# Expert weights spread over partitions by DMA in place of 32-row matmuls, and bias products in four row groups

**Profile.** The page is one execution under the profiler, slowest core; times in us unless marked ns, Lnnn a source line. Parts: engine busy times, 40 slices in busy tenths (PEclk is TensorE's granted clock), DMA queues, the critical chain, the costliest instruction groups (busy, mean ns, idle before and its releaser), DMA issues.

```text
span 1555.7 us, 21148 instructions
## 1 busy us (share of the span) xinstructions
PE 1448.6 (93%) x6904; PEld 1139.1 (73%) x6904; DVE 894.8 (58%) x1983; ACT 514.8 (33%) x1150; POOL 226.8 (15%) x242
## 2 busy tenths in 40 slices
PE   7889989889988579999999999999999999999996
PEld 5668767767776457777777777776777777777775
DVE  5766576476576577745555444546454556544555
ACT  2772683385295122122112112222112212212221
POOL 2222122031122279600000000000000000000000
PEclk9999999999999789999999999999999999999998
DMA  7704723550750133100020000011000003000001
GB/s 255 194 19 125 229 62 89 195 136 27 227 165 1 44 101 90 60 1 1 1 96 15 1 0 1 1 68 42 1 0 1 0 1 107 17 0 1 1 0 41
DMA packets 41310, 94.02 MB, mean 60 GB/s; under 512 B 4944, under 2 KB 10832, under 8 KB 38768
## 3 DMA queue, kind: packets, MB, share of 16 engines
q1 hardware_dynamic: 41200, 92.68, 19.4%
HBM read 61.21 MB, written 31.46 MB: 60 GB/s over the span
## 4 chain that ended last, share of the span: by engine, by line
PE 58%; DVE 5%; issue 1%; ACT 1%; DMA 0%; POOL 0%; SPq 0%; DVEq 0%; ACTq 0%; POOLq 0%
PE acc L1326 22%; PE ring L1248 21%; PE ring L1308 12%; PE ring L1290 1%; PE ring L1347 1%; PE acc L1375 0%; DVE stats L1510 0%; DVE h_hi L1439 0%; DVE h_lo L1440 0%; DVE stage L1508 0%; PE acc L1336 0%; ACT h L1227 0%; DVE g_lo L1461 0%; DVE h L1454 0%; PE ring L1368 0%
## 5 line engine op out<-in xcount | busy, mean ns | idle before, releaser
L1235 ACT ACTIVATE ring<-ring,b_sw 128x512 f32<-128x512 f32 x128 | 84.1, 661 | 401.8 <-PE ring L1308 401.7
L1248 PE MATMUL ring<-x_parts_hi,w_up_hi 128*128 128x512 f32 x512 | 201.8, 394 | 0.0
L1248 PE MATMUL ring<-x_parts_lo,w_up_hi 128*128 128x512 f32 x512 | 200.3, 391 | 0.0
L1248 PE MATMUL ring<-x_parts_hi,w_up_lo 128*128 128x512 f32 x512 | 200.3, 391 | 0.0
L1227 ACT ACTIVATE h<-ring,b_up 128x512 f32<-128x512 f32 x128 | 88.0, 689 | 252.3 <-PE ring L1248 224.2
L1448 DVE TENSOR_TENSOR h<-h,ring 128x512 f32<-128x512 f32 x96 | 61.7, 684 | 159.7 <-PE ring L1290 159.7
L476 ACT ACTIVATE a_probs<-a_probs,a_ntop 128x512 f32<-128x512 f32 (+3 forms) x256 | 140.6, 552 | 32.0 <-DVE a_ntop L813 22.7
L809 DVE CUSTOM_DVE_ANT_0 a_probs<-a_s,a_dist 128x512 f32<-128x512 f32 (+3 forms) x256 | 110.3, 487 | 60.0 <-PE a_s L663 52.5
L1439 DVE CAST h_hi<-h 128x512 fp32r<-128x512 f32 x128 | 63.2, 493 | 133.9 <-ACT h L1227 128.3
L1454 DVE TENSOR_TENSOR h<-h,ring 128x512 f32<-128x512 f32 x128 | 87.5, 683 | 83.8 <-ACT ring L1235 83.7
L1202 POOL TENSOR_SCALAR rstd<-mv 128x1 f32<-128x1 f32 x16 | 4.2, 264 | 889.1 <-DVE mv L1512 889.1
(11 more groups left out here) (234 smaller groups left out, 2825.4 us busy)
## 6 DMA issues: line engine op xcount, KB each, us to landing
qk_parts<-a_nat SPq DMA_DIRECT2D x32, 512.0 KB, 3.0
a_stack_q<-qk_parts SPq DMA_DIRECT2D x48, 256.0 KB, 5.0
a_stack_k<-qk_parts SPq DMA_DIRECT2D x48, 256.0 KB, 6.4
a_probs_t<-in_xt SPq DMA_DIRECT2D x4, 1024.0 KB, 4.8
a_x<-in_x SPq DMA_DIRECT2D x4, 1024.0 KB, 8.4
x_rows<-a_x SPq DMA_DIRECT2D x16, 256.0 KB, 6.2
stage<-x_rows SPq DMA_DIRECT2D x14, 256.0 KB, 2.9
out_rows<-stage SPq DMA_DIRECT2D x14, 256.0 KB, 2.0
```

Source lines behind the costliest of these rows:

```text
L1235: act.activation(z[:], z[:], ACT.Silu, bias=b_sw[:, sw_of(u), m:m + 1]).then_inc(s_silu, 1)
L1248: mm = pe.matmul(out, lhs, rhs, start=(n == 0), stop=(n == len(pairs) - 1))
```

**Timings so far.**

| what | value |
|---|---|
| time, median of 3 (lowest to highest) | 1555.91 us (1554.56 to 1560.43) |
| the profiled execution: its span | 1555.7 us |
| mean granted TensorE clock | 0.971 |
| TensorE matmul busy, share of the span | 1448.6 us, 93% |
| VectorE, ScalarE, GpSimd busy | 894.8, 514.8, 226.8 us |
| broadcast matmuls (L1290) | 48, 494 ns median |
| bias matmuls (L1336) | 32, 392 ns median |

**Computes.**

```python
for j in range(C):
    gate = xt @ Wg[j] + bg[j]
    _, ids = jax.lax.top_k(gate, K)
    in_top = jax.nn.one_hot(ids, NE).sum(-2) > 0
    w = jax.nn.softmax(jnp.where(in_top, gate, -jnp.inf), axis=-1)
    h = jnp.einsum('th,nhe->nte', xt, Wup) + bup[:, None, :]
    h = jax.nn.silu(jnp.einsum('nte,nef->ntf', h, Wsw) + bsw[:, None, :]) * h
    eo = jnp.einsum('nte,neh->nth', h, Wdn) + bdn[:, None, :]
    out = jnp.einsum('nth,tn->th', eo, w[:, :N])
    sh = (xt @ Wsu + bsu).reshape(-1, S, E)
    sh = _swiglu(sh, Wsa, bsa)
    out = out + sh.reshape(-1, S * E) @ Wsd + bsd
    xt = res + out
```

**Patch.** The six weight rows in full float32 go from one copy of the transposed weights (`w_rows`) to DRAM, and from there each row is loaded to all 128 partitions, into one of three tiles `wb`; VectorE multiplies h by such a tile, and no longer by a bank. The broadcast matmuls and their selectors go, and the ring has four slots a unit. The weights by token are laid out four times (128 columns for 32), so that after the transposition each group of 32 partitions has a copy, and each of the four bias matmuls reads its own group.

```diff
-        rows = sb("rows", [64, N * P], F32R)
-        wt = sb("wt", [64, S], F32R)
+        rows = sb("rows", [P, H], F32R)
+        wt = sb("wt", [P, S], F32R)
+        wb = sb("wb", [P, WB, S])
...
-            for what in ("h0", "h1", *(("wb",) if u >= SH else ()), "z0", "z1"):
+            for what in ("h0", "h1", "z0", "z1"):
...
             for n, (_, src, k) in enumerate(pieces):
                 if n == STAGES:
-                    sp.dma_start(h[32:64, 1, :], io["b_out"]).then_inc(s_bout, 16)
+                    sp.dma_start(h[:, 1, :], io["b_out"]).then_inc(s_bout, 16)
                 if n >= STAGES:
                     wait_split(sp, n - STAGES + 1)
                 sp.dma_start(piece(n), src).then_inc(s_staged[n % STAGES], 16)
             wait_split(sp, len(pieces))
 
+            def spread_weights(i, j):
+
+                n = i * C + j
+                apart(sp, s_wt, n + 1, s_passed["sp"])
+                sp.dma_start(wb_dram, w_rows[24:24 + N, :]).then_inc(s_wbout, 16)
+                apart(sp, s_wbout, 16 * n + 16, s_passed["sp"])
+                for e in range(N):
+                    if e >= WB:
+                        apart(sp, s_hw, ET * (n * N + e - WB + 1), s_passed["sp"])
+                    sp.dma_start(wb[:, e % WB, :], wb_dram[e:e + 1, :].to_broadcast([P, S])
+                                 ).then_inc(s_wb[e % WB], 16)
+
             def chunk(i, e, last):
 
+                for j in range(C):
+                    spread_weights(i, j)
                 if not last:
...
-                            act.activation(wt[0:32, :], bank("wt")[0:32, :], ACT.Copy)
-                            act.activation(wt[32:64, :], bank("wt")[0:32, :], ACT.Copy).then_inc(s_wt, 1)
+                            act.activation(wt[:], bank("wt")[:], ACT.Copy)
+                            act.activation(w_rows, bank("wt")[0:32, :], ACT.Copy).then_inc(s_wt, 1)
...
-                    def broadcast(u):
-                        free(SLOT["wb", u] - len(ring))
-                        if u == SH:
-                            pe.wait_ge(s_wt, i * C + j + 1)
-                        pe.matmul(bank(("wb", u))[:], rows[0:32, (u - SH) * P:(u - SH + 1) * P], wt[0:32, :],
-                                  start=True, stop=True).then_inc(s_slot, 1)
...
                     def out_bias():
                         for m in range(KT):
+                            own = slice(32 * m, 32 * (m + 1))
                             if j == 0:
-                                lhs, rhs = rows[32:64, m * P:(m + 1) * P], wt[32:64, :]
+                                lhs, rhs = rows[own, m * P:(m + 1) * P], wt[own, :]
                             else:
-                                lhs, rhs = wt[32:64, m * P:(m + 1) * P], rows[32:64, 0:H]
+                                lhs, rhs = wt[own, m * P:(m + 1) * P], rows[own, :]
                             pe.matmul(acc[m][:], lhs, rhs, start=False, stop=True).then_inc(s_acc, 1)
...
-                        if u >= SH:
-                            broadcast(u)
                         sw(u)
...
-                                mm = pe.transpose(bank("wt")[0:32, t * P:(t + 1) * P], gw[:, t, :],
+                                mm = pe.transpose(bank("wt")[:, t * P:(t + 1) * P], gw[:, t, :],
                                                   ident[:].bitcast(F32))
...
                 if u >= SH:
-                    dve.wait_ge(s_slot, filled(i, j, ("wb", u)))
+
+                    e = u - SH
+                    dve.wait_ge(s_wb[e % WB], 16 * ((i * C + j) * (N // WB) + e // WB + 1))
                     for m in range(ET):
-                        ins = dve.tensor_tensor(h[:, m, :], h[:, m, :], bank(("wb", u))[:], ALU.mult)
-                        if m == ET - 1:
-                            ins.then_inc(s_wb, 1)
-                    dve.wait_ge(s_wb, (i * C + j) * N + u - SH + 1)
+                        dve.tensor_tensor(h[:, m, :], h[:, m, :], wb[:, e % WB, :], ALU.mult).then_inc(s_hw, 1)
+                    dve.wait_ge(s_hw, ET * ((i * C + j) * N + u - SH + 1))
...
-                link(dve.tensor_copy(gw[:, :, 0:NE].bitcast(F32R), ex[:]))
-                link(dve.tensor_tensor(gw[:, :, NE:2 * NE], ex[:], gw[:, :, 0:NE], ALU.subtract))
-                dve.tensor_copy(gw[:, :, 16:32], gw[:, :, 0:16]).then_inc(s_gw, 1)
+                own = lambda a: a.rearrange("p t (g n) -> p t g n", g=1).to_broadcast([P, TT, KT, NE])
+                parts = gw[:].rearrange("p t (g n) -> p t g n", g=KT)
+                link(dve.tensor_copy(parts[:, :, :, 0:NE].bitcast(F32R), own(ex[:])))
+                link(dve.tensor_tensor(parts[:, :, :, NE:2 * NE], own(ex[:]), parts[:, :, :, 0:NE], ALU.subtract))
+                link(dve.tensor_copy(parts[:, :, :, 2 * NE:3 * NE], parts[:, :, :, 0:NE]))
+                dve.tensor_copy(parts[:, :, :, 3 * NE:4 * NE], own(ex[:])).then_inc(s_gw, 1)
```

More of the change, by code:

```diff
@@ L31 @@
 ATT_LINKS = 11
-FFN_LINKS = 94
+FFN_LINKS = 96
 def apart(eng, sem, value, passed):
@@ L942, in feed_forward @@
     STAGES = 2
+    WB = 3
     ctx = ExitStack()
@@ L963, in feed_forward @@
         ident = sb("ident", [P, P], F32R)
-        gate_t = sb("gate_t", [16, S])
+        row_space = sb("row_space", [64, S])
+        gate_t = row_space[0:16, :]
+        w_rows = row_space[32:64, :]
         fold = sb("fold", [16, 8])
@@ L974, in feed_forward @@
         ex = sb("ex", [P, TT, NE])
-        gw = sb("gw", [P, TT, 32])
+        gw = sb("gw", [P, TT, P])
         stats = sb("stats", [P, 2, 6])
@@ L980, in feed_forward @@
         zero = sb("zero", [P, 1])
-        pick = sb("pick", [64, 2])
+        pick = sb("pick", [P, 2])
+        wb_dram = nc.dram_tensor("expert_weights", [N, S], F32).ap()
         acc = [ctx.enter_context(nc.psum_tensor(f"acc{m}", [P, S], F32)) for m in range(KT)]
@@ L992, in feed_forward @@
                 n_slots += 1
-            for what in ("h0", "h1", *(("wb",) if u >= SH else ()), "z0", "z1"):
+            for what in ("h0", "h1", "z0", "z1"):
                 SLOT[what, u] = n_slots
                 n_slots += 1
-        assert n_slots % len(ring) == 0
+        TURN = n_slots
+        n_slots += -n_slots % len(ring)
         def bank(key):
@@ L1001, in filled @@
         def filled(i, j, key):
-            return i * (C * n_slots) + j * n_slots + SLOT[key] + 1
+            return i * (C * TURN) + j * TURN + SLOT[key] + 1
         def units(i, j, u):
@@ L1029, in feed_forward @@
         s_hsplit = sem("s_hsplit")
-        s_wb = sem("s_wb")
+        s_wbout = sem("s_wbout")
+        s_wb = [sem(f"s_wb{n}") for n in range(WB)]
+        s_hw = sem("s_hw")
         s_zread = sem("s_zread")
@@ L1087, in sw_of @@
             return max(u - 1, 0)
[L1089 to L1093, removed]
         s_passed = {eng: sem(f"passed_{eng}") for eng in ("sp", "pool", "dve")}
@@ L1171, in _ @@
             for t, value in ((half[:], -0.5), (zero[:], 0.0), (scratch, 0.0), (fold[:], 0.0), (before[:], 0.0),
-                             (pick[:], 0.0), (gate_t[:], 0.0)):
+                             (pick[:], 0.0), (gate_t, 0.0)):
                 step(pool.memset(t, value))
@@ L1179, in _ @@
             mark(before[:], ALU.is_ge, 0, [[-1, NE], [1, NE]], 0)
[L1181 to L1186, removed]
+            for g in range(KT):
+                step(pool.memset(pick[32 * g:32 * g + 16, 0:1], 1.0))
             pool.memset(half[:], -0.5).then_inc(s_prep, 1)
@@ L1215, in _ @@
                     act.wait_ge(s_slot, filled(i, j, "gate"))
-                    act.activation(gate_t[:], bank("gate")[0:16, :], ACT.Copy).then_inc(s_gatecopy, 1)
+                    act.activation(gate_t, bank("gate")[0:16, :], ACT.Copy).then_inc(s_gatecopy, 1)
                     for u in range(UNITS):
@@ L1272, in free @@
                             pe.wait_ge(s_h, ET * units(i, j, key[1]) + int(key[0][1]) + 1)
-                        elif key[0] == "wb":
-                            pe.wait_ge(s_wb, (i * C + j) * N + key[1] - SH + 1)
                         else:
@@ L1412, in _ @@
             dve.wait_ge(s_prep, 2)
[L1413 to L1418, removed]
+            bd = rows[:]
+            raw = h[:, 1, :]
+            low = h[:, 0, :]
             dve.wait_ge(s_bout, 16)
@@ L1421, in _ @@
             link(dve.tensor_tensor(low, raw, bd.bitcast(F32), ALU.subtract))
-            link(dve.tensor_scalar(pick[32:64, 1:2], pick[32:64, 0:1], -1.0, 1.0, ALU.mult, ALU.add))
-            link(dve.tensor_scalar(low, low, pick[32:64, 1:2], None, ALU.mult))
-            link(dve.scalar_tensor_tensor(out=bd, in0=bd.bitcast(F32), scalar=pick[32:64, 0:1], in1=low,
+            link(dve.tensor_scalar(pick[:, 1:2], pick[:, 0:1], -1.0, 1.0, ALU.mult, ALU.add))
+            link(dve.tensor_scalar(low, low, pick[:, 1:2], None, ALU.mult))
+            link(dve.scalar_tensor_tensor(out=bd, in0=bd.bitcast(F32), scalar=pick[:, 0:1], in1=low,
                                           op0=ALU.mult, op1=ALU.add))
```

(5 more changed lines are left out.)

**Forecast.** The prediction took TensorE to bound the steady part, with the first chunk deciding. Its sum was 1555.9 - 29.8 (broadcast matmuls) - 2 (bias products) + 1.5 (wider weights) + 47 (stall) + 2.4 (half clock) = 1575.0 us, range 1563 to 1585.

**After the run.** Run time went up by 1.3%.

| | before | after |
|---|---|---|
| time, median | 1555.54 us (4 runs) | 1576.44 us (4 runs, 1574.60 to 1578.03) |
| the profiled execution, span | 1555.7 us | 1574.8 us |
| mean granted TensorE clock | 0.971 | 0.960 |
| TensorE matmul busy | 1448.6 us, 93% | 1412.6 us, 90% |

The changed kernel is slower: ratio 1.0133, 95% interval 1.0115 to 1.0151. TensorE's recorded busy time falls by 36 us, and the kernel takes 20.9 us more.

A forecast was written before the change was run, and what follows sets the result against it.

The forecast's parts named there:

- A broadcast matmul costs 0.62 us, 48 are worth 29.8 us: Steady part, TensorE: each broadcast matmul costs 0.62 us; taking 48 away saves 29.8 us, all on the path.
- Splits end at 647.3 us, since two stage buffers tie them to the loads: First pass, GpSimd: a shorter set-up brings the last split's end from 648.8 to about 647.3 us; splitting cannot run much ahead.
- the rival: First pass: splits finish far sooner beside idle VectorE, weights arrive in time, 1526 us; faster by over 0.5% had chance 0.08.
- 8.0 us from the last split to the down product: First pass: store at most about 2 us, load 2.6, two multiplications 1.3, VectorE's rest 1.9; down-projection resumes near 655.3.
- Stall 47 us: First pass, TensorE: gated values wanted at 608.12 come late, down-projection resumes near 655.3, moving everything by 47 us.
- half clock 2.4 us: Just after the first-pass stall: TensorE restarts at half clock, as after gaps near 558 and 583, costing some 2.4 us.
- Four row groups save 2 us: Bias products on TensorE: in four row groups they may overlap, saving 2 us in all.
- Wider weights cost 1.5 us: Before TensorE's 2.3 us wait in three chunks: three instructions of 32 columns become four of 128, costing 1.5 us.

**Why the prediction was right.**

The forecast was 1575 us, slower, since the first pass would stall behind the weight pieces; measured are 1576.44 us. The main cause is the place of the new transfers in SyncE's program: they stand behind the wait for the last of 39 weight pieces. TensorE stands still for 44.1 us in the first pass, and with the first pass's store and loads moved between the weight pieces, and nothing else changed, the kernel took 1530.6 us, 45.8 us less, and 1.6% less than before the change. Moved half way it took 1546.4 us, with a gap of 16.9 us. "DMA: Bandwidth & Descriptors" of the Trainium skill, section "Anatomy of one DMA — SWDGE (gpsimd) path", says that a wait on a semaphore is made by the issuing sequencer before it dispatches; the trace agrees: the rows were ready at 589.6 us and the store left at 643.8, when the last split ended.

Point by point:

- *A broadcast matmul costs 0.62 us, 48 are worth 29.8 us.* Right. A second pass fell from 120.38 to 116.67 us, 0.62 for each of its six; putting such matmuls back cost 28.3 us of 29.8. Behind the gap the trace has 24.6 us of saving for 47 of them (29.1 us). Of the missing 4.5 us 2.0 are the half clock, 1.1 the longer wait of two chunks named below, 0.3 the turns to the next entry, and 0.8 two idle times without a releaser (0.55 and 0.28 us) soon after two of these turns. But the other stretches at half clock (six to eight steps of 0.43 us each) go the other way, three with 4.6 us in the kernel before and two with 2.9 in the changed one, so 2.0 us stay unassigned.
- *Splits end at 647.3 us, since two stage buffers tie them to the loads.* This is the term that was mis-sized. They ended at 643.7: before the stall they ran 0.8 us ahead of the kernel before, and then five pieces took about 12.9 us in place of 14.2, while VectorE stood still. A low-part split on GpSimd took 1.26 us beside an idle VectorE, 1.28 to 1.63 beside a busy one. So the rival (weights in time after all, because GpSimd speeds up) had a true part, and it was small: together with the shorter set-up 5.1 us, 3.6 more than forecast, and not the whole stall.
- *8.0 us from the last split to the down product.* Measured 8.0 (643.77 to 651.80), in part by two misses that cancel: the store took 1.4 us for 2, the load 3.15 for 2.6; the rest is VectorE's, as forecast.
- *Stall 47 us, half clock 2.4 us.* Measured 43.7 us of shift, and one step of 0.56 and nine of 0.43 us in place of 0.23, about 2 us. The prediction took the half clock from two gaps of about 2 us in the kernel before; the trace has 1.91 us of idle time before the one at 583 and 0.71 before the one at 558, and a granted clock of 0.50 behind both.
- *Four row groups save 2 us.* Wrong for the changed kernel, which got nothing of it. The products do overlap (1.19 us became 0.50), but at four ends of first passes TensorE waits for VectorE's low part of x anyway (2.2 us from down product to gate product, before and after), and at the three turns to the next entry the distances add up to 4.64 us, 4.33 before. With the transfers moved early they add up to 2.50.
- *Wider weights cost 1.5 us.* Near, and in part by luck: the prediction read TensorE's wait of 2.3 us in three chunks, and the trace has it in two, where it grew from 2.35 and 2.33 to 2.97 and 2.85 us, 1.1 us in all. The fourth instruction and the wider ones are 0.4 us of each.

That the sum came within 1.5 us is in part luck. The stall was put 3.3 us too long (47 for 43.7), and the rest of the sum, the savings less the costs, 3.3 us too high (27.9 for 24.6), so in the two profiled executions the misses cancel.

**What to carry to other kernels.**

When a transfer is added to an engine's program, read what that program is waiting for at the time at which the data is ready, in every phase: the steady part was bought for 4.7 us of latency that nobody saw, and the start-up phase, once per launch, cost more than all eight passes gave. A small matmul between full ones is priced by the starts around it, not by its length. Making products overlap is worth nothing where the next instruction waits for another engine.

**What the runs showed of the hardware.**

- A 32-row matmul of 512 columns among 128-row ones costs 0.62 us, 2.7 steps of 0.23: the step before it is 0.32 to 0.33, its own 0.42 and the next 0.34 us, 1.08 in all where two steps would do. "TensorE: Matmul & The Clock Gate" of the Trainium skill, section "Why this matters for your kernels", puts a single such matmul at the time of a full one; by that, an estimate with the step of 0.23 us, the 48 would have been worth 11 us. The measured 28.3 us decide: so many did 48 of them cost when they were put back.
- Four 32-row matmuls in four row groups start together and are recorded with 0.50 us for the four, against 1.19 us in one row group, 2.4 times. "TensorE: Matmul & The Clock Gate" of the Trainium skill, section "Measured speedup vs the span model", has 3.07 times for four of 512 columns; the trace agrees in kind, with 2.4 times.
- GpSimd and VectorE slow each other. VectorE's subtraction of two tiles in SBUF took 0.69 us with GpSimd idle and 1.41 to 1.67 us while GpSimd split weights, GpSimd's low-part split 1.26 us with VectorE idle and up to 1.63 beside it. VectorE's multiplication of a tile by a PSUM bank took 0.65 to 0.69 us either way. "GPSIMD Engine Reference" of the Trainium skill, section "Specifications", says that the SBUF interfaces are shared and that VectorE instructions with two SBUF inputs contend; the trace agrees. In the kernel with the early transfers, VectorE's multiplication by the weights, now with two SBUF inputs, joined them: 91 of 96 took 0.68 or 0.69 us, five in the first pass 1.52 to 1.77.
